# Copying the transform's first rows ahead of two squares on ScalarE, and GpSimd instead of VectorE for the last addition of a finished piece

### What is the reference?

```python
def step_of_ode(t, y):                     # _L1_conv_ref, 6 steps, dt = 1/6
    h = relu(_group_norm(y, gn1_w, gn1_b))          # 32 groups of one channel
    h = _concat_conv(t, h, conv1_w, conv1_b)        # a channel of t ahead, 3x3, padding 1
    h = relu(_group_norm(h, gn2_w, gn2_b))
    h = _concat_conv(t, h, conv2_w, conv2_b)
    return y + dt * _group_norm(h, gn3_w, gn3_b)

# x: (16, 32, 112, 112) f32; _L0_conv_ref: a 2-D DCT of each 112x112 plane
y = jnp.einsum('kh,bchw->bckw', Dh, x)
y = jnp.einsum('lw,bckw->bckl', Dw, y)
...
x = x + _L0_conv_ref(_gn(x))
x = x + _L1_conv_ref(_gn(x), ...)
return x
```

### Which lines change?

Of ScalarE's three copies `copied(0)`, `copied(1)`, `copied(2)` in phase 3, the first now stands ahead of the squares of pairs 2 and 3 of phase 2; the other two stay. `last_add` goes from VectorE, where it stood ahead of the last split, to GpSimd, where it stands behind the second slot's `seam`, with the same operands. On both engines it stands in a branch that leaves it out in the first group.

```diff
@@ -577,6 +577,17 @@
                 last.then_inc(xn_done, 1)
                 pool.wait_ge(xn_done, (NBATCH - 1) * (n - HALVES) + b)
 
+            def last_add(n):
+
+                pool.wait_ge(fin_in, 32 * n + 32)
+                pool.sem_inc(pool_gate, 1)
+                o = fin[:, 2, :].rearrange("p (n j r) -> p n r j", j=NA, r=2)
+                a = fin[:, 0, :].rearrange("p (n r j) -> p n r j", j=NA, r=2)
+                b = fin[:, 1, :].rearrange("p (n r j) -> p n r j", j=NA, r=2)
+                nc.gpsimd.tensor_tensor(o, a, b, ALU.add).then_inc(add_done, 1)
+                pool.wait_ge(add_done, n + 2)
+                pool.sem_inc(pool_gate, 1)
+
             def setup():
 
                 for slot in range(SLOTS):
@@ -644,6 +655,12 @@
                 if kind == MID:
                     normalise(HALVES * (g + 1) + s, 3)
                 seam(1, conv_at(g, s, 4), fixes + 3, pows)
+                if kind == MID:
+                    pool.sem_inc(pool_gate, 1)
+                    with pool.If(g > 0):
+                        last_add(g * HALVES + s)
+                if kind == LAST_MID and s < HALVES:
+                    last_add(g * HALVES + s)
 
             with pool.Fori(0, GROUPS - 1) as g:
                 for s in range(HALVES):
@@ -756,6 +773,10 @@
                 def posted(what, slot):
                     return NPOST * (posts_before(g, s, kind) + POSTS[kind].index((what, slot)) + 1)
 
+                def copied(b):
+                    if kind == MID:
+                        batch_copy(b, NBATCH * hn + b, tps)
+
                 def final_state(slot, k):
 
                     act.wait_ge(yup_done, yup + NP * slot + 2 * k + 2)
@@ -817,6 +838,7 @@
                 squares(1, 1, c, sq + 5)
                 evacuate(1, 1, s, 2, 2, c)
                 evacuate(1, 1, s, 2, 3, c)
+                copied(0)
                 squares(1, 2, c, sq + 6)
                 squares(1, 3, c, sq + 7)
                 if kind == FIVE:
@@ -833,11 +855,6 @@
 
                 c = conv_at(g, s, 3)
 
-                def copied(b):
-                    if kind == MID:
-                        batch_copy(b, NBATCH * hn + b, tps)
-
-                copied(0)
                 copied(1)
                 evacuate(0, 0, s, 3, 0, c)
                 copied(2)
@@ -1127,14 +1144,6 @@
                                                in1=part(y[slot], k), op0=ALU.mult, op1=ALU.mult,
                                                accum_out=zsum[:, slot, k, 2:3]).then_inc(yz_done, 1)
 
-            def last_add(n):
-
-                dve.wait_ge(fin_in, 32 * n + 32)
-                o = fin[:, 2, :].rearrange("p (n j r) -> p n r j", j=NA, r=2)
-                a = fin[:, 0, :].rearrange("p (n r j) -> p n r j", j=NA, r=2)
-                b = fin[:, 1, :].rearrange("p (n r j) -> p n r j", j=NA, r=2)
-                nc.vector.tensor_tensor(o, a, b, ALU.add).then_inc(add_done, 1)
-
             def pair_stats(slot, k, c, conv1s=0):
 
                 dve.wait_ge(evac_done, NP * c + k + 1)
@@ -1270,7 +1279,7 @@
             for k in range(NP):
                 split(1, 0, k, 1, None, NP + k)
 
-            def step(g, s, kind, adds=False):
+            def step(g, s, kind):
                 u = STEPS * g + s
                 hn = HALVES * (g + 1) + s
                 yz = 2 * NP * (5 * g + s)
@@ -1415,11 +1424,6 @@
                 if kind == FOUR:
                     start_stats(0, g + 1, range(7))
                 added(2)
-                if kind == MID:
-                    with dve.If(g > 0):
-                        last_add(g * HALVES + s)
-                if adds:
-                    last_add(g * HALVES + s)
                 split_for(4, 3)
                 stats_of(3, 2)
                 stats_of(3, 3)
@@ -1429,9 +1433,8 @@
                     step(g, s, MID)
                 step(g, 4, FOUR)
                 step(g, 5, FIVE)
-            for s in range(HALVES):
-                step(GROUPS - 1, s, LAST_MID, adds=True)
-            step(GROUPS - 1, 4, LAST_MID)
+            for s in range(STEPS - 1):
+                step(GROUPS - 1, s, LAST_MID)
             step(GROUPS - 1, 5, LAST)
 
             dve.wait_ge(x1_tail, 16 * HALVES)
```

### Where does the old version spend its time?

How to read it: one execution, slowest core, us unless ns; L and a number is a source line. 1 busy time by engine, 2 the same in 40 slices (tenths; PEclk the granted TensorE clock), 3 DMA queues, 4 the chain that set the end, 5 groups by cost and what they waited for, 6 DMA issues and landing times.

```text
span 3465.9 us, 148163 instructions
## 1 busy us (share of the span) xinstructions
PE 3005.5 (87%) x61684; PEld 2541.5 (73%) x61684; DVE 2717.9 (78%) x6273; ACT 2440.3 (70%) x3819; POOL 875.2 (25%) x1293
## 2 busy tenths in 40 slices
PE   3699988999889998899988999899988999888984
PEld 2578776777777787678767877777777777777873
DVE  6688876888868887788877888688886888768883
ACT  0377777677776777777776777777777767787774
POOL 3134311432123221223212331133311332111111
PEclk8799998999999999899999999999998999999997
DMA  3400033112231330322304213221133113131014
GB/s 84 89 22 22 25 55 96 49 49 80 37 96 49 91 72 4 96 77 69 68 18 112 66 49 68 59 87 49 50 67 96 49 49 92 25 95 59 31 49 112
DMA packets 370208, 217.56 MB, mean 63 GB/s; under 512 B 354544, under 2 KB 354912, under 8 KB 367456
## 3 DMA queue, kind: packets, MB, share of 16 engines
q1 hardware_dynamic: 369504, 207.64, 24.2%
HBM read 104.85 MB, written 77.07 MB: 52 GB/s over the span
## 4 chain that ended last, share of the span: by engine, by line
ACT 23%; PE 23%; issue 20%; DVE 20%; POOL 6%; DMA 3%; SPq 3%; DVEq 1%; POOLq 0%; ACTq 0%
PE cps L1482 16%; ACT z L714 8%; ACT z L682 6%; DVE y L1118 3%; PE sps L1597 3%; POOL m L562 3%; ACT unread_z L702 3%; PE tps L1588 3%; SPq L449 2%; DVE ha L1114 2%; DVE bnt L1144 2%; ACT hb L713 2%; ACT ha L713 2%; DVE hb L1114 2%; DMA y<-xa 2%
## 5 line engine op out<-in xcount | busy, mean ns | idle before, releaser
L1482 PE MATMUL cps<-ha,w 64*64 64x392 f16 (+1 forms) x27648 | 1418.8, 347 | 126.3 <-ACT z L682 75.4
L1482 PEld LDWEIGHTS cps<-ha,w 64*64 64x64 f16 x27648 | 1081.1, 110 | 332.0 <-issue 159.0
L1482 PE MATMUL cps<-hb,w 64*64 64x392 f16 x27648 | 1278.5, 334 | 20.8 <-issue 14.1
L1482 PEld LDWEIGHTS cps<-hb,w 64*64 64x64 f16 x27648 | 1091.7, 108 | 114.3 <-issue 25.9
L682 ACT ACTIVATE z<-cps,bias_now 128x784 f32<-128x784 f32 (+2 forms) x1056 | 759.1, 737 | 582.3 <-PE cps L1482 578.4
L519 POOL TENSOR_TENSOR small<-small,half 128x1 f32<-128x1 f32 x304 | 168.1, 553 | 1646.0 <-DVE small L1018 1008.4
L1114 DVE TENSOR_TENSOR ha<-z,ha 128x784 f16<-128x784 f32 (+2 forms) x384 | 385.0, 1003 | 150.4 <-ACT z L714 145.6
L1114 DVE TENSOR_TENSOR hb<-z,hb 128x784 f16<-128x784 f32 (+2 forms) x384 | 374.8, 976 | 86.6 <-ACT z L714 77.8
L1144 DVE BATCH_NORM_STATS2 bnt<-z 128x6 f32<-128x392 f32 (+1 forms) x768 | 385.8, 547 | 56.1 <-ACT z L682 55.7
L1118 DVE SCALAR_TENSOR_TENSOR y<-z,small,y 128x784 f32<-128x784 f32 (+2 forms) x384 | 396.4, 1035 | 0.1
L714 ACT ACTIVATE z<-z,small 128x784 f32<-128x784 f32 (+2 forms) x384 | 396.1, 1031 | 0.0
(11 more groups left out here) (161 smaller groups left out, 2650.9 us busy)
## 6 DMA issues: line engine op xcount, KB each, us to landing
xa<-x_dram SPq DMA_DIRECT2D x128, 196.0 KB, 5.1
y<-xa SPq DMA_DIRECT2D x16, 1568.0 KB, 7.6
y_dram<-y SPq DMA_DIRECT2D x128, 196.0 KB, 4.7
x_dram<-x1s SPq DMA_DIRECT2D x30, 784.0 KB, 6.0
fin<-y_dram SPq DMA_DIRECT2D x30, 784.0 KB, 7.5
xs<-in_x_dram SPq DMA_DIRECT2D x116, 196.0 KB, 4.5
fin<-x_dram SPq DMA_DIRECT2D x28, 784.0 KB, 5.7
out_dram<-fin SPq DMA_DIRECT2D x28, 784.0 KB, 3.6
```

The lines of the kernel that those rows point to most:

```text
L1482: return pe.matmul(dst, w[hin * 64:(hin + 1) * 64, kx, a, wl, :], src[:, :, 0:NA], start=(what == "X" and n == 0), stop=(what == "Y" and n ...
```

### What were the times without the change?

| what | value |
| --- | --- |
| time, median of 3 (lowest to highest) | 3459.21 us (3457.57 to 3469.12) |
| time of the profiled execution | 3467.75 us |
| its span | 3465.9 us |
| mean granted TensorE clock | 0.935 of full speed |

### What did the forecast say?

The prediction took TensorE to set the pace where the change acts. It summed 31 us for the copy and 3 us for the addition to 34 us, giving 3425 us, range 3404 to 3450.

### Faster or slower?

The kernel now needs 0.52% more time.

| what | before | after |
| --- | --- | --- |
| time, median of 8 runs | 3459.44 us | 3477.99 us |
| lowest to highest | 3454.46 to 3469.12 us | 3472.94 to 3485.22 us |
| ratio, 95% interval | | 1.0052, 1.0038 to 1.0065 |

What follows compares the result with a forecast made beforehand.

Steps and rivals of the forecast that it cites:

- The wait for the copy of the first rows goes: Phase 3 of each of the 28 MID steps: TensorE's 2.36 us wait for ScalarE's first-rows copy (66.2 us in all) disappears.
- About 1.1 us a step remain of it: MID steps: of the 2.36 us, about 1.1 us is kept, as TensorE's wait ahead of the third columns grows.
- 28 x 1.1 = 31 us for the copy: All 28 MID steps: moving ScalarE's first copy ahead of two squares and the last state part gains 31 us.
- 3 us gained by taking the addition off VectorE: Behind the third columns: the addition leaves VectorE (1.78 us), takes 3.48 us on GpSimd; gain 3 us, partly from earlier input loads.
- The way to a slower kernel that the forecast named: GpSimd's addition slows VectorE's updates and splits beside it by about 2 us a step: 28 us more, 3487 us; slower 0.06.

### Why was the prediction wrong: the update that waits for GpSimd, and the clock?

In 28 steps, the MID steps, a part of the next group's transform runs between TensorE's convolutions, in four batches: TensorE multiplies rows, ScalarE copies them, TensorE multiplies columns, VectorE adds the result.

**The main cause.** GpSimd's addition, put behind its two copies at the second image's seam, runs just when VectorE's last update of that image is due. The update reads two tensors from SBUF and ends only behind GpSimd's instruction, which reads two as well: 3.43 us instead of 0.90. The delay passes through ScalarE's last state part, its last evacuations, its biases and its copy of the fourth rows, and TensorE waits 2.5 us at the next convolution's start. The copy's move alone brought the kernel to 3373.8 us; with the addition on GpSimd as well it took 3478.0. So the addition cost 104 us and the copy gained 86, which makes up the 18.5 us that were lost. With GpSimd writing only, in the same place and for longer, the kernel took 3378.0 us.

The Trainium skill says in "SBUF — State Buffer", section "Who interferes with whom", that an instruction of VectorE with two inputs in SBUF contends with one of GpSimd that reads SBUF, not with one that only writes it. By the section "Summary: rules for kernel authors" of the Trainium skill's same page, the second of the two to issue is blocked until the first has finished. By these rules the update must wait here, the writes must not matter, and shorter additions must mean shorter waits; the runs agree with each (the update took 3.43 us beside the addition, 0.90 beside the writes, 1.05 beside an addition cut in four, with 0.95 us more for the split behind it).

**The wait for the copy of the first rows goes: right.** It was 66.2 us in 28 steps, and no such wait is left.

**About 1.1 us a step remain of it: right, at full clock.** The statistics behind it wait for VectorE's product sum, VectorE's last split moves in front of its sum of the statistics, and the wait ahead of the third columns grew from 29.3 to 38.1 us, as the forecast said it would; in the step shown these columns start 1.1 us earlier. The windows below (length, then busy us and instructions of TensorE, its weight loads, VectorE, ScalarE and GpSimd, then granted clock, DMA share and GB/s) are, for the kernel before, a step at full clock, the step behind it, and two stretches of that second step, around the wait for the first copy and behind it:

```profile
718.06:784.29 66.23, 62.10 (x1314) 51.98 (x1310) 58.45 (x141) 49.60 (x81) 22.91 (x32) 1.00 0.21 64
...
784.29:853.60 69.31, 65.11 (x1314) 54.02 (x1310) 58.36 (x141) 49.61 (x82) 22.91 (x32) 0.95 0.20 61
...
829.29:834.29 5.00, 2.60 (x40) 1.93 (x31) 3.74 (x8) 3.75 (x8) 0.00 (x0) 0.96 0.00 0
...
834.29:839.29 5.00, 5.00 (x45) 3.58 (x48) 3.97 (x16) 1.11 (x2) 2.86 (x5) 0.50 0.00 0
```

and, with the copy alone moved, one step and the stretches at the same places in it:

```profile
694.40:759.43 65.03, 62.05 (x1314) 52.08 (x1310) 58.30 (x141) 49.72 (x81) 23.14 (x32) 1.00 0.21 65
...
739.40:744.40 5.00, 4.12 (x67) 3.09 (x60) 4.43 (x13) 3.95 (x9) 0.10 (x1) 1.00 0.00 0
...
744.40:749.40 5.00, 5.00 (x92) 3.63 (x91) 4.34 (x14) 3.06 (x5) 3.25 (x6) 1.00 0.02 5
```

At full clock a step went from 66.23 to 65.03 us, a gain of 1.2 us.

**28 x 1.1 = 31 us for the copy: too small, because the clock was left out.** The move alone gained 86 us. Before the change TensorE was busy for 2.60 of the 5 us around its wait, and in the step shown the clock was then granted at 0.50 of full speed (1.2 GHz) in the next 5 us; this step has 65.11 us of TensorE's work instead of 62.10 and takes 69.31 us. Of the 21 MID steps that are not the first of their group 14 took 67.7 us or more before. With the copy moved TensorE is busy for 4.12 of the 5 us in that place, the clock stays at 1.00 there, and none of the 21 takes more than 65.8 us. From the starts of ScalarE's bias instructions in the traces the 28 MID steps took 1930.4 us before and 1841.8 with the copy alone: 88.6 us, of which 28 x 1.2 = 34 are the wait. The rest, some 55 us, is put down to the clock by subtraction; no run held the clock fixed. TensorE's own time bears it out: over these steps it was busy for 60 us less for the same matmuls, and the mean granted clock over the four MID steps of a group lay between 0.95 and 0.97 before and between 0.98 and 1.00 with the copy alone. The sums over the seven groups, before and with the copy alone:

```profile
sum 1930.36, PE 1802.03; mean PE 257.43
```

```profile
sum 1841.82, PE 1741.97; mean PE 248.85
```

**3 us gained by taking the addition off VectorE: wrong in sign and size, and the step that made the forecast fail.** Its two parts both failed. VectorE's 1.78 us were worth nothing: with the addition still on VectorE the kernel took 3373.8 us, and with none there and GpSimd only writing, 3378.0. And its length on GpSimd, 3.5 us as forecast, was taken for harmless, since it lies behind the third columns and the next statistics have slack: in the forecast's sum that overlap has no price. But the update that the addition holds back lies behind the third columns as well, and it has no slack: the fourth batch's rows are copied only behind it, in ScalarE's order, and with the copy alone moved TensorE started the fourth columns 0.05 us behind that copy's end. In the kernel after, a step with the addition takes 67.8 us at full clock, 2.7 more than with the copy alone, and the next one, where the granted clock is lower, 69.2:

```profile
695.87:763.65 67.78, 62.18 (x1306) 52.14 (x1306) 59.41 (x139) 49.70 (x81) 26.65 (x33) 1.00 0.20 62
...
763.65:832.83 69.18, 63.63 (x1306) 53.10 (x1306) 59.33 (x139) 49.71 (x81) 26.44 (x33) 0.98 0.20 61
```

In the last group, which has no transform, the four steps with the addition take 64.8 us and more, where they take 60.9 with the copy alone (the first 68.4 and 65.1). By the starts of the same bias instructions the addition on GpSimd cost 77 us in the MID steps (the new wait is 59.3 us of them), 15 in these four and 8 in the steps behind the MID ones, together 100 us, against spans of 3471.4 and 3372.0 us.

**The way to a slower kernel that the forecast named,** an addition on GpSimd that slows VectorE's updates and splits by about 2 us a step and ends at 3487 us, is what happened, with one update blocked by 2.5 us and 3478 us. That its time lies so near is luck: it set 56 us for the slowing against 28 for the copy, and the runs gave 104 against 86. A slower kernel had been given a chance of 0.06. Three facts of the trace before spoke for more. The update and the splits, which read two tensors, fill VectorE's time behind the seam. ScalarE has the fourth rows' copy in its order behind that update. And the two engines already held each other up: GpSimd's normalising instructions, all of one shape, took 0.43 to 1.83 us each (the first row, in ns: least, median, most). Four of them took 4.26 us beside VectorE's splits and update, and 2.21 us in another place of the step, where VectorE mostly read one operand.

```profile
L575 POOL TENSOR_SCALAR xn<-xs,m x336: 427/764/1831, 198.0 to 2916.5; 112x112 f32<-112x112 f32 x168
```

```profile
1172.14 1.20 DVE L1114 TENSOR_TENSOR ha<-z,ha 128x896 f16<-128x896 f32 x1
...
1172.61 4.26 POOL L575 TENSOR_SCALAR xn<-xs,m 112x112 f32<-112x112 f32 x4 [0.21 <-POOL xn L575]
...
1187.53 2.21 POOL L575 TENSOR_SCALAR xn<-xs,m 112x112 f32<-112x112 f32 x4
```

### What carries over to other kernels?

Before work goes from VectorE to GpSimd, list the VectorE instructions that fall into its span and read two tensors from SBUF: each of them can be held up for most of a GpSimd instruction that reads (here 3.43 us instead of 0.90), however little GpSimd is used on average (28% of the span here). If it must go there, short instructions bound the wait (here 77 us back from four pieces). A place where VectorE reads one operand should be better still, as its statistics ran beside the addition undisturbed (1.03 us for two); no run put the addition there. And price a TensorE wait together with the granted clock behind it: here a wait worth 1.2 us a step at full clock was worth 3 with what the clock lost after it.

### What did the hardware show that was not expected?

- The blocked update ends 0.72 us after GpSimd's instruction, though a free one takes 0.90 us.
- Taking turns costs GpSimd too: its four pieces took 5.95 us beside VectorE's two-operand instructions, and the addition in one piece 3.53. A part of it may be the price of four instructions, as the shortest piece took 1.14 us.
- Of two steps that do the same work one took 66.23 us and the next 69.31, with a granted clock of 1.00 and 0.95 on the mean.
